# Sum terms of an eight-core group-attention kernel moved from ScalarE and GpSimd to TensorE, with a new order of the stages

**Profiler page.** The page is one execution under the profiler, slowest core; times in us unless marked ns, Lnnn a source line. Parts: engine busy times, 40 slices in busy tenths (PEclk is TensorE's granted clock), DMA queues, the critical chain, the costliest instruction groups (busy, mean ns, idle before and its releaser), DMA issues.

```text
span 169.2 us, 3643 instructions; the slowest of 8 cores (167.7 to 169.2 us)
## 1 busy us (share of the span) xinstructions
PE 123.0 (73%) x1324; PEld 61.5 (36%) x1324; DVE 133.9 (79%) x281; ACT 87.1 (51%) x125; POOL 106.8 (63%) x161
## 2 busy tenths in 40 slices
PE   0201855897987969796977599759975999898780
PEld 0201855533443424342432245224522454353330
DVE  0565961978779999999999987999799668686942
ACT  4250103055683539453945394529452846767453
POOL 7441505667995987598759875996599697506100
PEclk9999999997898799879999959995999699999876
DMA  4992980578169638913882269325842985000333
GB/s 126 250 308 72 228 230 0 124 185 189 24 146 214 158 75 208 214 28 77 198 193 55 67 163 217 72 62 134 213 110 60 218 200 172 0 4 0 124 123 127
DMA packets 11842, 22.70 MB, mean 134 GB/s; under 512 B 2224, under 2 KB 4272, under 8 KB 11824
## 3 DMA queue, kind: packets, MB, share of 16 engines
q1 hardware_dynamic: 11632, 21.91, 51.5%
q0 software_dynamic: 192, 0.56, 1.1%
HBM read 2.96 MB, written 2.10 MB: 30 GB/s over the span
## 4 chain that ended last, share of the span: by engine, by line
DVE 43%; PE 26%; issue 20%; ACT 4%; DMA 2%; POOL 2%; DVEq 0%; SPq 0%; ACTq 0%; POOLq 0%
PE zps L889 18%; DVE pre L731 8%; DVE xs L672 5%; DVE wsum L805 5%; DVE small L699 5%; DVE pre L796 3%; DMA xin<-x_in 2%; DVE gate L753 2%; PE zps L962 2%; ACT slope L535 2%; DVE small L779 2%; DVE xmid L818 2%; PE wps L954 1%; DVE xs L664 1%; PE sps L865 1%
## 5 line engine op out<-in xcount | busy, mean ns | idle before, releaser
L889 PE MATMUL zps<-rep,whi 128*32 128x512 f16 (+1 forms) x768 | 72.8, 434 | 0.0
L889 PE MATMUL zps<-rep,wlo 128*32 128x512 f16 (+1 forms) x384 | 42.5, 431 | 0.0
L889 PEld LDWEIGHTS zps<-rep,whi 128*32 128x32 f16 (+1 forms) x768 | 22.5, 106 | 25.0 <-issue 10.0
L453 POOL TENSOR_TENSOR pre<-pre,sgx 128x1024 f32<-128x1024 f32 x8 | 19.0, 2374 | 10.1 <-ACT pre L520 10.1
L731 DVE SCALAR_TENSOR_TENSOR pre<-zps,bias,slope 128x1024 f32<-128x1024 f32 (+1 forms) x17 | 20.6, 1213 | 5.4 <-ACT slope L535 5.4
L535 ACT ACTIVATE slope<-zps,slope_b,par 128x1024 f32<-128x1024 f32 (+1 forms) x17 | 19.3, 1140 | 2.7 <-PE zps L889 2.7
L556 ACT ACTIVATE wps<-wps,small 128x1024 f32<-128x1024 f32 x7 | 7.6, 1087 | 23.7 <-DVE small L811 23.7
L407 POOL TENSOR_TENSOR gate<-gx,colp 128x1024 f32<-128x1024 f32 x8 | 18.9, 2364 | 0.7
L753 DVE SCALAR_TENSOR_TENSOR gate<-thw,gate 128x1024 f32<-128x1024 f32 x8 | 18.6, 2330 | 0.0
L371 POOL TENSOR_TENSOR small<-small,nums 128x2 f32<-128x2 f32 x8 | 5.7, 714 | 20.5 <-DVE small L706 13.2
L889 PEld LDWEIGHTS zps<-rep,wlo 128*32 128x32 f16 (+1 forms) x384 | 11.4, 107 | 10.8 <-issue 5.4
(11 more groups left out here) (137 smaller groups left out, 228.8 us busy)
## 6 DMA issues: line engine op xcount, KB each, us to landing
rep<-hl SPq DMA_DIRECT2D x60, 136.0 KB, 2.6
rep<-hl SPq DMA_DIRECT2D x32, 131.8 KB, 2.4
rep<-hl SPq DMA_DIRECT2D x32, 127.5 KB, 2.6
xin<-x_in SPq DMA_DIRECT2D x3, 512.0 KB, 10.3
out<-xin SPq DMA_DIRECT2D x3, 512.0 KB, 2.8
par<-par_in SPq DMA_DIRECT2D x1, 840.0 KB, 7.9
rep<-hl POOLq DMA_DIRECT2D x4, 136.0 KB, 4.0
xin<-x_in SPq DMA_DIRECT2D x2, 256.0 KB, 3.8
```

What stands on the lines that cost most here:

```text
L453: g.tensor_tensor(pre[0][:], pre[0][:], sgx[n.parity][:], ALU.add).then_inc(sem("pre_b"), 1)
L889: ins = t.matmul(zps[k][g * CG:(g + 1) * CG, half * HALF:(half + 1) * HALF], w[0:used, la, k, d, :], rows, start=(d == 0 and p == 0), stop ...
```

**Starting point.**

| | before |
|---|---|
| device time, median of 3 executions | 172.11 us (171.7 to 172.2) |
| span of the profiled execution, slowest core | 169.2 us |
| span of the other cores | 167.7 to 169.0 us |
| VectorE (DVE) busy | 133.9 us (79%) |
| TensorE (PE) busy | 123.0 us (73%) |
| GpSimd (POOL) busy | 106.8 us (63%) |
| ScalarE (ACT) busy | 87.1 us (51%) |
| DVE's share of the chain that ended last | 43% |

**Task.**

```python
x = x + ref(_gn(x), layer 0 weights);  x = x + ref(_gn(x), layer 1 weights)
# ref, on gx of shape (128, 32, 32, 32):
hw = einsum('oi,bilk->bolk', w_hw, concat([mean over w, mean over h])) + b_hw
gate = gx * sigmoid(x_h) * sigmoid(x_w)
x1 = (gate - mu) * rsqrt(var + EPS) * gn_w + gn_b
br1 = prelu(conv2d(gx, w_b1, b_b1, padding=1), a_b1) + gx
br2 = prelu(conv2d(gx, w_b2, b_b2, padding=2, dilation=2), a_b2) + gx
x2 = einsum('oi,bihw->bohw', w_cat, concat([br1, br2])) + b_cat
x11 = softmax(mean of x1 over pixels);  x21 = softmax(mean of x2 over pixels)
weights = einsum('gc,gchw->ghw', x11, x2) + einsum('gc,gchw->ghw', x21, x1)
out = gx * sigmoid(weights)
```

**Change tried.**

- The largest convolution weight, from which the scale of the float16 weights is made, was a maximum over all partitions on GpSimd. Now a TensorE matmul with ones sums the partitions' maxima. The maximum of gn_b is made on VectorE by transposes.
- The term of gx in the last sum was a scaled copy on ScalarE (`scaled_gx`) that GpSimd added to the first branch (`sum_first`), which ScalarE had scaled (`scaled_first`). These three stages go. Six float16 matmuls of 512 columns (`weights_gx`) add the term in PSUM, from the high and low parts.
- The factors of the branches are now in the matrix of the last float32 matmul (`v_blk`) and in small vectors, made once in `setup_consts`.
- From pass 2 on, squares are summed about the mean (ScalarE waits for the mean), and `pivot` and three small operations of `moments` go. `gate_input` goes from VectorE to GpSimd. Small VectorE operations with two tensor inputs become operations with one tensor input and per-partition scalars.
- The lists of stages have a new order: in TensorE's list `weights` goes ahead of six of the convolution's twelve parts instead of three; `gate_rows` goes from after `constant_terms` to the head of VectorE's round.
- The buffer of high and low parts has three copies instead of two.

```diff
...
+HLS = 3
...
         gx = [sb(f"gx{i}", [P, NPIX]) for i in range(4)]
-        hl = [sb(f"hl{i}", [P, 2, H * PITCH], F16) for i in range(2)]
+        hl = [sb(f"hl{i}", [P, 2, H * PITCH], F16) for i in range(HLS)]
         rep = [sb(f"rep{i}", [P, G, 2, PADDED], F16) for i in range(REPS)]
...
-        sgx = [sb(f"sgx{i}", [P, NPIX]) for i in range(2)]
         slope = [sb(f"slope{k}", [P, NPIX]) for k in range(2)]
...
-            def setup_largest(n):
-
-                pool.wait_ge(sem("wmax"), 2 * LAYERS + 1)
-                g.partition_all_reduce(wmaxr[:], wmax[:], P, bass.bass_isa.ReduceOp.max).then_inc(sem("wmaxr"), 1)
-
             def deviation(n):
...
+            def gate_input(n):
+
+                need(pool, "negm", n)
+                need(pool, "xs", n)
+                g.tensor_scalar(hwin[n.n % 4][:], xs[n.n % 4][:], 1.0 / W, sm("negm", n),
+                                ALU.mult, ALU.add).then_inc(sem("hwin"), 1)
 
...
+                g.tensor_tensor(sm("rwv", n), sm("rg", n), col("gn_w_v", n.layer), ALU.mult).then_inc(sem("rwv"), 1)
                 g.tensor_tensor(sm("rw", n), sm("rg", n), col("gn_w_n", n.layer), ALU.mult).then_inc(sem("rw"), 1)
+                need(pool, "rw", n)
+                need(pool, "negmu", n)
+                g.tensor_scalar(sm("shift", n), sm("rw", n), sm("negmu", n), vec["gn_b"][n.layer],
+                                ALU.mult, ALU.add).then_inc(sem("shift"), 1)
 
...
-            def sum_first(n):
-
-                need(pool, "sgx", n)
-                need(pool, "spre1", n)
-                g.tensor_tensor(pre[0][:], pre[0][:], sgx[n.parity][:], ALU.add).then_inc(sem("pre_b"), 1)
-
-            run_steps([(deviation, 0), (normalise, 0), (setup_largest, 0), (replicate_share, 0),
-                       (deviation, 1), (normalise, 1), (half_scale, 0), (gate_columns, 0), (gate_mean, 0),
-                       (half_scale, 1), (totals, 0)],
-                      [(sum_first, -1), (gate_columns, 1), (deviation, 2), (totals, 1), (normalise, 2),
-                       (low, 2), (gate_rstd, 0), (gate_mean, 1), (half_scale, 2)],
-                      [(sum_first, -1), (gate_rstd, 0), (sum_first, 0)])
+            run_steps([(deviation, 0), (normalise, 0), (half_scale, 0), (replicate_share, 0),
+                       (deviation, 1), (normalise, 1), (half_scale, 1), (gate_input, 0), (gate_columns, 0),
+                       (totals, 0), (gate_input, 1)],
+                      [(gate_mean, 0), (deviation, 2), (half_scale, 2), (gate_rstd, 0), (totals, 1), (normalise, 2),
+                       (low, 2), (gate_columns, 1), (gate_input, 2)],
+                      [(gate_mean, 0), (gate_rstd, 0)])
 
         @block.scalar
...
 
                 need_x(act, n)
                 need(act, "sqx", n - 1)
-                a.activation(junk[0][:], x_of(n)[:], ACT.Square, bias=x_of(n)[:, 0:1], scale=-1.0,
-                             accum_out=sm("xsq", n)).then_inc(sem("sqx"), 1)
+                if n.n < 2:
+                    a.activation(junk[0][:], x_of(n)[:], ACT.Square, bias=x_of(n)[:, 0:1], scale=-1.0,
+                                 accum_out=sm("xsq", n)).then_inc(sem("sqx"), 1)
+                    return
+                need(act, "negm", n)
+                a.activation(junk[0][:], x_of(n)[:], ACT.Square, bias=sm("negm", n),
+                             accum_out=sm("ssq", n)).then_inc(sem("sqx"), 1)
...
             def high(n):
 
                 need(act, "nmr", n)
-                if (n - 2).live:
-                    need_first_blocks(act, n - 2)
-                    need_last_block(act, n - 2)
-                dst = hl[n.parity][:, :, :].rearrange("p e (h w) -> p e h w", w=PITCH)
+                if (n - HLS).live:
+                    need_first_blocks(act, n - HLS)
+                    need_last_block(act, n - HLS)
+                need(act, "wgx", n - HLS)
+                dst = hl[n.n % HLS][:, :, :].rearrange("p e (h w) -> p e h w", w=PITCH)
...
-            def scaled_gx(n):
-
-                need(act, "gx", n)
-                if n.n == 0:
-
-                    act.wait_ge(sem("consts"), 1)
-                need(act, "pre_b", n - 2)
-                a.activation(sgx[n.parity][:], gx[n.n % 4][:], ACT.Identity,
-                             scale=col("v12", n.layer)).then_inc(sem("sgx"), 1)
-
-            def scaled_first(n):
-
-                need(act, "pre1", n)
-                if n.n == 0:
-
-                    act.wait_ge(sem("consts"), 1)
-                a.activation(pre[0][:], pre[0][:], ACT.Identity, scale=col("vs", n.layer, 0)).then_inc(sem("spre1"), 1)
 
...
                     w = weights_bank(n)[:, at]
-                    a.activation(w, w, ACT.Tanh, bias=sm("kap", n), scale=0.5).then_inc(sem("tanhw"), 1)
+                    a.activation(w, w, ACT.Tanh, bias=sm("kap", n),
+                                 scale=col("half_tanh", n.layer)).then_inc(sem("tanhw"), 1)
...
-            run_steps([(square_x, 0), (high, 0), (square_x, 1), (softmax_gn_b, 0), (high, 1), (gates, 0),
-                       (gates, 1)],
+            run_steps([(square_x, 0), (high, 0), (square_x, 1), (softmax_gn_b, 0), (high, 1), (gates, 0)],
                       [(slope2, -1), (square_x, 2), (gates, 1), (square_gate, 0), (exponent, -1),
-                       (scaled_gx, 0), (slope1, 0), (final, -2), (high, 2), (tanh_weights, -1),
-                       (scaled_first, 0)],
-                      [(slope2, -1), (scaled_gx, 0), (exponent, -1), (slope1, 0), (square_gate, 0),
-                       (scaled_first, 0), (half(slope2, 0), 0), (half(slope2, 1), 0), (final, -2),
-                       (tanh_weights, -1), (exponent, 0), (final, -1), (half(tanh_weights, 0), 0),
+                       (slope1, 0), (high, 2), (tanh_weights, -1), (final, -1)],
+                      [(slope2, -1), (square_gate, 0), (exponent, -1), (slope1, 0), (tanh_weights, -1),
+                       (half(slope2, 0), 0), (half(slope2, 1), 0), (final, -1),
+                       (exponent, 0), (half(tanh_weights, 0), 0),
                        (half(tanh_weights, 1), 0), (half(final, 0), 0), (half(final, 1), 0)])
...
-                v.tensor_copy(wmax[:, 2 * LAYERS:3 * LAYERS], vec_of("gn_b")).then_inc(sem("wmax"), 1)
-                then(v.tensor_scalar(sign, alpha, 1.0, 2.0, ALU.is_le, ALU.mult))
+                    v.tensor_reduce(wmax[:, 2 * LAYERS + la:2 * LAYERS + la + 1], par[:, la, C_CATN:C_CATN + 2 * P], AX.X,
+                                    ALU.max, apply_absolute_value=True).then_inc(sem("wmax"), 1)
+                then(v.tensor_copy(gnb_rep[:], vec_of("gn_b").unsqueeze(2).broadcast_to([P, LAYERS, CG])))
+                for la in range(LAYERS):
+                    ins = v.transpose(gnb_all[:, la], gnb_rep[:, la])
+                then(ins)
+                v.tensor_reduce(single["negbmax"][:], gnb_all[:], AX.X, ALU.max, negate=True).then_inc(sem("negbmax"), 1)
                 v.tensor_scalar(single["half_b_hw"][:], vec_of("b_hw"), 0.5, None, ALU.mult).then_inc(sem("scaled_vec"), 1)
                 v.tensor_scalar(single["gn_w_n"][:], vec_of("gn_w"), float(NPIX) ** 0.5, None,
                                 ALU.mult).then_inc(sem("scaled_vec"), 1)
...
             def setup_weights(n):
 
 
-                dve.wait_ge(sem("wmaxr"), 1)
-                v.tensor_scalar(single["negbmax"][:], wmaxr[:, 2 * LAYERS:3 * LAYERS], -1.0, None,
-                                ALU.mult).then_inc(sem("negbmax"), 1)
-                largest = wmaxr[:, 0:2 * LAYERS].rearrange("p (l k) -> p l k", k=2)
-                then(v.tensor_scalar(p2, largest, 2.0 ** -100, None, ALU.max))
-                then(v.tensor_scalar(p2.bitcast(I32), p2.bitcast(I32), 0x7F800000, None, ALU.bitwise_and))
-                v.scalar_tensor_tensor(unscale, p2, 2.0 ** -14 / GX, sign, ALU.mult, ALU.mult)
-                then(v.reciprocal(scale, p2))
-                then(v.scalar_tensor_tensor(scale, scale, 2.0 ** 14, sign, ALU.mult, ALU.mult))
+                dve.wait_ge(sem("largest"), 1)
+                then(v.tensor_scalar(p2[:], wps[:, LARGEST], 2.0 ** -20, None, ALU.max))
+                then(v.tensor_scalar(p2[:].bitcast(I32), p2[:].bitcast(I32), 0x7F800000, None, ALU.bitwise_and))
+                p2_conv = p2[:, 0:2 * LAYERS].rearrange("p (l k) -> p l k", k=2)
+                v.tensor_scalar(unscale, p2_conv, 2.0 ** -14 / GX, None, ALU.mult)
+                then(v.reciprocal(scale, p2_conv))
+                then(v.tensor_scalar(scale, scale, 2.0 ** 14, None, ALU.mult))
                 v.scalar_tensor_tensor(bias, b_conv, float(GX), scale, ALU.mult, ALU.mult)
...
+            def setup_consts(n):
+
+
+
+                p2_cat = p2[:, 2 * LAYERS:3 * LAYERS]
+                least, size, small_v, base, vs_base, vs_base_r, whole_v, per_share = (
+                    single[name][:] for name in ("least_v", "size_v", "small_v", "v_base", "vs_base", "vs_base_r",
```

(190 more changed lines are left out.)

44 lines of the change are left out of this document (18 added, 26 removed).

**Predicted.** The prediction took VectorE to bound the loop, then VectorE and TensorE nearly alike. From 172.1 us it took 13 for six rounds, 3 at the start and 1 at the end: 155 us, predicted as 155.5, range 149 to 164 us.

**Effect.** Run time went up by 9.1%.

The kernel became slower: 187.16 us (186.51 to 187.66) against 171.77 us, a ratio of 1.091 with a 95% interval of 1.087 to 1.095. The prediction was 155.5 us. These runs include executions whose cores differ in span and in TensorE's clock, and that difference turns out to be a part of the cause; in the kernel before the clocks differ as well (0.897 to 0.957 in its profile), but the spans hardly do (167.7 to 169.2 us).

The account below looks back on a forecast made before the run.

Parts of the forecast that it names:

- VectorE sets the pace: In the loop: VectorE, busy 15.42 of 17.0 us, limits the round; six full rounds give 6 x 2.2 = 13 us.
- the 2.3 us estimated: VectorE's loss per round: 1.3 us for pivot, moments and gate's input, up to 1 us for the gate's rows.
- rounds of 14.8 us: In the loop: expected round after the change, about 14.8 us, bound by VectorE and TensorE nearly alike.
- TensorE's six new matmuls cost 1.5 us: Per round on TensorE: six float16 matmuls cost 1.5 us, at most 3.0, filling 3.1 us of idle time.
- The gate's rows lose up to 1 us: VectorE's 3.00 us operation in each round: moved away from GpSimd's low part, it returns up to 1 us.
- The start gains 3 us: Before the first convolution: GpSimd's maximum over partitions and 5.62 us of its idle time go; 3 us taken off.
- The end loses 1 us with GpSimd's sum: At the kernel's end: the same sum on GpSimd goes, about 1 us less.
- The strongest way to be slower: On TensorE: half the convolution waits behind the last sum; rounds over 17.5 us, kernel 176 us; slower had chance 0.05.

**Why the change made the kernel slower, and where the forecast failed.**

The main cause is the new place of one small operation. The gate's input, a scaling of 64 columns, was put last in GpSimd's round, behind the low part (2.06 us) and the gate's columns (2.35 us), while TensorE asks for it at the head of its next round, ahead of the statistics from which GpSimd's next round starts. TensorE idled 24.5 us in all for it, 20 us more than with the operation moved ahead. That closed a ring of the two engines as long as the old round of 17 us, so the time saved on VectorE bought nothing; and it put a part of TensorE's convolution inside the ring, where the matmuls' clock counts. Moving this one operation ahead of GpSimd's two large ones, with all else of the change kept, took the kernel from 187.2 to 173.9 us, 13.3 of the 15.4 us that it had lost.

Most of the loss itself is the clock. In the loop, a core at a granted clock of 1.00 (2.4 GHz) made a round in 17 us; at a mean of 0.76, with long pieces at 1.2 GHz, it took 20 us for the same matmuls, as TensorE's part of the ring grew from 4.4 to 7.9 us. In one execution two cores with mean clocks of 0.97 ended after 172.4 and 173.1 us, six with 0.86 to 0.91 after 182.1 to 184.6 us, and the slowest core is the kernel's time. The kernel before ended after 167.7 to 169.2 us on all cores, so 3 to 5 us were lost even at the better clock. Before the change, a core at 1.00 and one at 0.80 both had rounds of 17 us, since TensorE's slow matmuls only filled its idle time. With 24 matmuls whose result nobody reads put into each of the loop's waits for the gate's input, the clocks were 0.925 to 0.984 and the kernel took 176.8 us. The Trainium skill, page "TensorE: Matmul & The Clock Gate", section "What's actually happening", says that the clock is throttled by default and activity releases it; by that rule filling the wait brings the clock up, and this run agrees, with clocks of 0.925 to 0.984 where six cores had 0.86 to 0.91, and 10.4 us less with more work. The two causes overlap: taking out the wait takes out both the ring and the idle time.

Point by point:

- *VectorE sets the pace, at 15.42 us busy in 17.0, so its work taken away shortens the round by 2.2 us.* This is the step that failed. The work did go away, 17.6 us over the kernel, and in a round at full clock 16.5 us of work became 12.6, more than the 2.3 us estimated. But a round of engines that each run a fixed list is as long as the longest ring of waits through them, and the forecast added up busy time without following the new lists. Most of the ring of 17.2 us could have been estimated ahead: GpSimd was busy for 12.98 us of a round before and loses a sum of 2.37, which leaves 10.6 us, and TensorE's stages from the matmul for the gate to the variance, 4.4 us at full clock, stand between one of its rounds and the next. That is 15 us before the gate's input itself, which took 1.34 us, and before the hand-overs; it leaves no room for rounds of 14.8 us.
- *TensorE's six new matmuls cost 1.5 us and fill idle time.* The size was right: at full clock they take 1.5 us of a round, and 2.7 us at the lower clock. They don't bound: with four of the six left out the kernel took 190.2 us, not less.
- *The gate's rows lose up to 1 us by moving away from the low part.* They lost more, 3.00 to 1.22 us. The place at the head of the round had a price that the forecast left out: VectorE idled 11.1 us for the gate's columns. With the gate's input moved, this was the next link, in a round of 16.5 us.
- *The start gains 3 us.* It gained 4.8 us: the first convolution starts at 27.5 instead of 32.3 us. But in the following round TensorE waited 6.2 us for the gate's input of pass 2.
- *The end loses 1 us with GpSimd's sum.* Behind the last convolution it lost about 3 us, but the last two convolutions took longer: from TensorE's last matmul for the gate to the end of the convolution it was 22 us before (131.4 to 153.8 us) and 27 us after (133.7 to 161.2 us), both on cores at full clock there. In the chain of that stretch the last sum stands ahead of half of each convolution, as in the last point below. That this order costs the 5 us is read from the chain; no run put it back at the end alone.
- *The strongest way to be slower is the last sum, with half the convolution behind it.* In the changed kernel this was not the ring that bound: putting TensorE's old order back by itself made it slower, 195.9 us, because the matmuls that read the high part then freed its buffer later. It was the next ring. With the gate's input ahead of GpSimd's two large operations and the gate's rows moved behind the mean, the second PReLU and the branch sums on VectorE, the kernel took 180.6 us, and its chain ran from the second PReLU over the softmax and the last sum to the half of the convolution behind it. From there TensorE's old order gave 167.8 us, and the exponent ahead of the gate's square 173.6 to 176.9 us. The forecast named a real ring and did not see the one that came first, nor that a slower clock would be paid for in full.

What stays open: why the cores of one execution differ in their clock by up to 0.11 with the same program, and why leaving out four of the six gx matmuls made the kernel 3 us longer. TensorE's old order was not tried with the gate's input moved alone, which took 173.9 us, so the 167.8 us need not be the best order. The version of 167.8 us has rounds of 15 to 16 us, still longer than the 14.8 us forecast; its chain runs over VectorE and ScalarE and was not taken further.

**What to carry to other kernels.**

When a change moves stages between in-order lists, walk the ring before adding up busy time: start at the last stage of one engine's round, follow who waits for it at the head of the next round, and go on until you are back; that length bounds the round, however idle the engines are. Put a small operation that another engine needs at its head ahead of the large ones nobody waits for. A link taken out shows only the next ring, so an edit can cost 9 us in one state of the order and give 13 us in another; and where TensorE comes into a ring, count its work at both levels of its clock.

**What the runs showed of the hardware.**

The gate's input takes 0.32 us on GpSimd when nothing large of VectorE runs beside it, and 1.34 us in the kernel after, where the gate's rows start on VectorE 0.07 us ahead of it. Timeline of core 4:

```profile
120.49 1.22 DVE L776 SCALAR_TENSOR_TENSOR gate<-thw,gate 128x1024 f32<-128x1024 f32 x1 [1.42 <-POOL gate L416]
120.56 1.34 POOL L404 TENSOR_SCALAR hwin<-xs,small 128x64 f32<-128x64 f32 x1
```

It ends 0.2 us after the large one, so a small operation on the critical path paid 1.0 us per round for its neighbour. The Trainium skill, page "SBUF — State Buffer", section "SBUF: two separate sides", says that VectorE and GpSimd lock a shared pair of ports for whole instructions, also where VectorE's has two inputs from SBUF and GpSimd's reads SBUF, and that the other blocks fully; both rows agree, and so does the gate's rows' fall from 3.00 to 1.22 us once no low part ran beside them.

Matmuls whose result nobody reads made the kernel 10.4 us faster, and the same list of instructions ran 172.4 us on one core and 184.6 us on another of the same chip, at mean granted clocks of TensorE of 0.97 and 0.86; in a round of 17 or 20 us both kinds of core had the same 166 matmuls and nearly the same busy time on VectorE, ScalarE and GpSimd.
